# Causal mask inside the row maximum on VectorE in place of a mask matmul on TensorE

## What was changed

The mask matmul at the end of each row tile's scores, the two bfloat16 tables that it reads and their making are gone. The row maximum is now a `tensor_tensor_reduce`: it adds a float32 mask (zeros, then the triangle of -1e30 in the last 128 columns) to the scores, scales by -1, writes the negated masked scores back to PSUM and accumulates their minimum, which is the negated maximum. The exponential reads these with scale -1. The mask takes 4 KiB of each partition, so x1_group and h2T of sequence 0, chunk 0 change places, and the loads of the first two x1 groups and of W2 are issued later. The order of all other work is the same on every engine.

```diff
-        ident16 = kept("ident16", [P, P], BF16)
-        mask16 = kept("mask16", [P, P], BF16)
...
-        mask = placed("mask", late, [P, P])
+        fill = placed("fill", late, [P, P])
+        mask = placed("mask", PLACE["mask"], [P, NT * P])
...
             def load_group(f):
+                if f < 2:
+                    sp.wait_ge(scores_done, NT * (HEADS - 1))
...
             def load_w2(j):
                 if j == 0:
-                    sp.wait_ge(h2T_lo_done, KB * CHUNKS)
+                    sp.wait_ge(a_done, STEPS * (B - 1))
...
-            sp.wait_ge(mean_made, 1)
-            sp.dma_start(mask[:], t["mask"]).then_inc(mask_in, 16)
+            sp.wait_ge(mask_cleared, 1)
+            sp.dma_start(mask[:, (NT - 1) * P:], t["mask"]).then_inc(mask_in, 16)
...
-                if slot == LAST_SLOT - 30:
+                if slot == LAST_SLOT - 22:
                     load_group(0)
                     load_group(1)
...
             def scores(g, i):
                 if n == 0:
-                    pe.wait_ge(masks_made, 1)
                     pe.wait_ge(mod_done, 3)
...
-                    diagonal = end == (i + 1) * P
                     ins = three(pe, s_ps[n % 2][:, c:end], q[par][:, 0, rows_], q[par][:, 1, rows_],
-                                k[par][:, 0, c:end], k[par][:, 1, c:end], True, not diagonal)
-                    if diagonal:
-                        ins = pe.matmul(s_ps[n % 2][:, i * P:end], ident16[:], mask16[:], start=False, stop=True)
+                                k[par][:, 0, c:end], k[par][:, 1, c:end], True, True)
...
                 act.activation(probs[:, p_column(i):p_column(i + 1)], s_ps[n % 2][:, 0:width], ACT.Exp,
-                               bias=neg_max[:, par, i:i + 1], accum_out=row_sum[:, par, i:i + 1]).then_inc(exp_done, 1)
+                               bias=neg_max[:, par, i:i + 1], scale=-1.0, accum_out=row_sum[:, par, i:i + 1]).then_inc(exp_done, 1)
...
             def maxima(g, i):
-                dve.tensor_reduce(neg_max[:, g % 2, i:i + 1], s_ps[n % 2][:, 0:(i + 1) * P], AX.X, ALU.max,
-                                  negate=True).then_inc(max_done, 1)
+                if n == 0:
+                    dve.wait_ge(mask_in, 16)
+                s = s_ps[n % 2][:, 0:(i + 1) * P]
+                dve.tensor_tensor_reduce(out=s, in0=s, in1=mask[:, (NT - 1 - i) * P:], scale=-1.0, scalar=-3.0 * MASKED, op0=ALU.add,
+                                         op1=ALU.min, accum_out=neg_max[:, g % 2, i:i + 1]).then_inc(max_done, 1)
...
-            dve.wait_ge(ident_in, 16)
-            dve.wait_ge(mask_in, 16)
-            dve.wait_ge(mean_made, 1)
-            dve.tensor_copy(ident16[:], ident[:])
-            dve.tensor_copy(mask16[:], mask[:]).then_inc(masks_made, 1)
...
+            pool.memset(mask[:, 0:(NT - 1) * P], 0.0).then_inc(mask_cleared, 1)
```

More of the change, by code:

```diff
@@ L266, in build @@
         gate_steps = sem("gate_steps")
-        masks_made = sem("bf16_tables_made")
+        mask_cleared = sem("mask_cleared")
         weights_hi, weights_lo, weights_lo_pool = sem("weights_hi"), sem("weights_lo"), sem("weights_lo_pool")
@@ L1102, in _ @@
             act.wait_ge(half_set, 2)
-            act.activation(mean_of[:], mask[:], ACT.Copy).then_inc(mean_made, 1)
+            act.activation(mean_of[:], fill[:], ACT.Copy).then_inc(mean_made, 1)
             modulation(0)
@@ L1177, in _ @@
                         act.wait_ge(a_done, STEPS * (B - 1))
+                        act.wait_ge(h2T_lo_done, KB * CHUNKS)
                         combo_high(j, w2_f32[j])
@@ L1394, in h2T_low @@
                 dve.wait_ge(h2T_hi_done, f * KB + m + 1)
+                if f == 0 and m == 0:
+                    dve.wait_ge(max_done, NT * HEADS)
                 dve.tensor_tensor(h2T_lo[b % 2][c][:, m, :], xg[:, c, m, :], h2T_hi[b % 2][c][:, m, :].bitcast(F32),
@@ L1646, in _ @@
             pool.memset(minus_half[:], -0.5).then_inc(half_set, 1)
-            pool.memset(mask[:], 1.0 / D).then_inc(half_set, 1)
+            pool.memset(fill[:], 1.0 / D).then_inc(half_set, 1)
+            pool.memset(mask[:, 0:(NT - 1) * P], 0.0).then_inc(mask_cleared, 1)
             pool.wait_ge(half_set, 2)
```

## The computation

```python
h = _layernorm(x) * (1 + ca) + sa
q, k, v = h @ wq[head], h @ wk[head], h @ wv[head]      # per head; q and k go through fractional_rope
s = einsum('bhik,bhjk->bhij', q * DH**-0.5, k * DH**-0.5)
s = s - 1e+30 * less(i, j)                              # causal mask
p = softmax(s, axis=-1)
x = x + ga * (einsum('bhij,bhjv->bihv', p, v) @ wo)
h = _layernorm(x) * (1 + cb) + sb
x = x + gb * (relu(h @ W1 + b1) @ W2 + b2)
```

## Baseline

| | before |
| --- | --- |
| median of 3 runs | 2764.92 us (2763.28 to 2769.22) |
| the profiled execution | 2763.94 us, span 2762.1 us, mean granted clock of TensorE 0.989 |
| busy: PE, DVE, ACT, POOL | 96%, 60%, 45%, 46% |
| the stretch from 1000 to 1100 us (attention) | PE 97.52, DVE 69.53, ACT 61.65, POOL 74.47 us busy |
| chain that ended last, by engine | PE 86%, DVE 6%, POOL 3%, DMA 2% |

### One profiled run, no edit

One profiled execution on the slowest core, in us unless ns is written; L12 is line 12 of the kernel. 1 busy time (PEld: TensorE's weight loads), 2 busy tenths in 40 slices (PEclk: granted clock), 3 DMA queues, 4 the chain that ended last, 5 costly groups with the idle time before them and its releaser, 6 DMA issues.

```text
span 2762.1 us, 34751 instructions
## 1 busy us (share of the span) xinstructions
PE 2655.1 (96%) x12680; PEld 2177.0 (79%) x12680; DVE 1643.9 (60%) x2556; ACT 1244.3 (45%) x2251; POOL 1261.9 (46%) x801
## 2 busy tenths in 40 slices
PE   3999999999999999999889999999999899999999
PEld 1787888877888888888777888888887688888887
DVE  4454554447776767776855454454443866777776
ACT  2333333347666666665634333333333544444443
POOL 2333344459677777776556454555444310110110
PEclk7999999999999999999999999999999999999999
DMA  5887888742333333333255455555565587777775
GB/s 177 221 196 144 188 178 188 159 148 78 111 108 103 115 115 99 104 107 122 73 183 198 176 202 210 198 183 179 214 235 211 193 285 249 235 253 249 254 254 172
DMA packets 260970, 488.10 MB, mean 177 GB/s; under 512 B 45744, under 2 KB 82864, under 8 KB 260800
## 3 DMA queue, kind: packets, MB, share of 16 engines
q1 hardware_dynamic: 260800, 485.89, 56.8%
HBM read 284.35 MB, written 201.46 MB: 176 GB/s over the span
## 4 chain that ended last, share of the span: by engine, by line
PE 86%; DVE 6%; POOL 3%; DMA 2%; issue 1%; ACT 1%; SPq 1%; DVEq 0%; ACTq 0%; POOLq 0%
PE banks L324 27%; PE banks L326 27%; PE banks L325 27%; PE banks L765 4%; DVE neg_max L1291 1%; POOL probs L1579 1%; DVE pT_lo L1308 1%; PE banks L748 1%; PE banks L684 1%; DMA ln_stats<-mean_rstd 1%; POOL w_s L1637 0%; POOL w L1637 0%; DVE oT_lo L1318 0%; DMA operand<-a_operands 0%; DVE x_out L1445 0%
## 5 line engine op out<-in xcount | busy, mean ns | idle before, releaser
L1579 POOL TENSOR_SCALAR probs<-probs,inv_sum 128x512 f32<-128x512 f32 (+6 forms) x256 | 427.2, 1680 | 106.1 <-DVE inv_sum L1298 105.5
L1098 ACT ACTIVATE operand_hi<-operand 128x512 fp32r<-128x512 f32 x448 | 281.3, 634 | 324.1 <-PE banks L326 273.1
L1423 DVE TENSOR_TENSOR operand_lo<-operand,operand_hi 128x512 fp32r<-128x512 f32 x448 | 328.5, 754 | 163.0 <-ACT operand_hi L1098 160.1
L324 PE MATMUL banks<-h2T_hi,w_hi 128*128 128x512 f32 x1024 | 400.1, 391 | 5.9 <-POOL w_lo L1596 4.1
L326 PE MATMUL banks<-h2T_hi,w_lo 128*128 128x512 f32 x1024 | 400.1, 391 | 0.0
L325 PE MATMUL banks<-h2T_lo,w_hi 128*128 128x512 f32 x1024 | 400.0, 391 | 0.0
L324 PE MATMUL banks<-operand_hi,w_combo_hi 128*128 128x512 f32 x896 | 351.3, 392 | 14.6 <-DVE operand_lo L1423 14.2
L325 PE MATMUL banks<-operand_lo,w_combo_hi 128*128 128x512 f32 x896 | 349.6, 390 | 0.0
L326 PE MATMUL banks<-operand_hi,w_combo_lo 128*128 128x512 f32 x896 | 349.6, 390 | 0.0
L1075 ACT ACTIVATE a_stage<-banks,b_columns 128x512 f32<-128x512 f32 x256 | 173.3, 683 | 266.6 <-PE banks L326 250.9
L990 ACT ACTIVATE pT_hi<-banks 128x512 fp32r<-128x512 f32 (+3 forms) x384 | 187.8, 490 | 229.4 <-PE banks L765 229.1
(11 more groups left out here) (145 smaller groups left out, 5653.2 us busy)
## 6 DMA issues: line engine op xcount, KB each, us to landing
operand<-a_operands SPq DMA_DIRECT2D x224, 512.0 KB, 4.9
a_operands<-a_stage SPq DMA_DIRECT2D x64, 1024.0 KB, 4.4
a_operands<-a_stage SPq DMA_DIRECT2D x64, 768.0 KB, 3.6
qk_rows<-qk_stage SPq DMA_DIRECT2D x128, 256.0 KB, 4.1
xn<-in_x SPq DMA_DIRECT2D x16, 1024.0 KB, 6.2
xt<-in_xT SPq DMA_DIRECT2D x16, 1024.0 KB, 8.3
v_rows<-v_stage SPq DMA_DIRECT2D x64, 256.0 KB, 3.9
x_res<-in_xT SPq DMA_DIRECT2D x64, 256.0 KB, 3.0
```

Of the source, the lines that this page charges most:

```text
L324: pe.matmul(out, a_hi, b_hi, start=start, stop=False)
L1098: act.activation(op_hi[step % RINGS][:], operand[:, r % 4, step % 2, :], ACT.Copy).then_inc(op_hi_done, 1)
L1423: dve.tensor_tensor(op_lo[step % RINGS][:], operand[:, step // 2 % 4, step % 2, :], op_hi[step % RINGS][:].bitcast(F32), ALU.subtract).the ...
L1579: pool.tensor_scalar(p, p, inv_sum[:, g % 2, i:i + 1], None, ALU.mult).then_inc(norm_done, 1)
```

## Measured

Change in run time: -0.51%.

| | before | after |
| --- | --- | --- |
| median of 6 runs | 2763.42 us (2760.43 to 2769.22) | 2749.72 us (2746.08 to 2754.31) |
| span of the profiled execution | 2762.1 us | 2744.3 us |
| PE, DVE busy from 1000 to 1100 us | 97.52, 69.53 us | 97.00, 73.28 us |

The change makes the kernel 13.7 us faster: the ratio is 0.9949, with an interval of 0.9935 to 0.9962, which is 10 to 18 us. The two profiled spans differ by 17.8 us; the profiled execution of the changed kernel was its fastest.

What follows compares the result with a forecast made beforehand. TensorE, busy 97.52 of 100 us, was taken to set attention's pace. Saving 31 us minus some 14 (3 to 10 us behind the widest maximum, as much again from lost slack) nets 17 us: 2748 us, range 2732 to 2782.

Steps and rivals of the forecast that it cites:

- Each mask matmul costs TensorE 0.12 us: In TensorE's queue in attention: 0.12 us goes with each of 256 mask matmuls, 31 us in all.
- all 31 us would be on the path: On TensorE in attention: the 31 us of removed mask matmuls all count, as long as VectorE keeps up.
- The new pass runs at the rate of the old reduce: On VectorE: new row maximum pass at the old rate, 681 to 687 ns for 512 columns, plus 0.1 to 0.3 us.
- The way to a slower kernel: VectorE's pass takes two cycles, widest about 2.3 us: about 60 us lost against 31 saved, 2794 us; chance of slower 0.25.
- VectorE's added time, 0.1 to 0.3 us a pass, comes through whole behind the widest maximum, 3 to 10 us: Once per head TensorE waits for VectorE behind the widest row maximum: 32 times 0.1 to 0.3 us, 3 to 10 us lost.
- As much again, 3 to 10 us, where shorter slots turn slack into waits: In TensorE's shortened slots, slack becomes waits: as much lost again as the 3 to 10 us behind the widest maximum.
- The sum, 31 less 14: Whole kernel: 31 us of mask matmuls saved, minus some 14 us coming back, a net gain of 17 us.
- The later loads cost nothing that lasts: At the later-issued loads and the start: no lasting cost.

## Review

### Why the prediction was right, and where one term was not

The forecast was 2748 us, the measured time 2749.72, and the direction and size were right. Step by step:

- **Each mask matmul costs TensorE 0.12 us.** This held. With the matmuls put back behind row tiles 2 to 6 alone the whole gain was gone (2765.20 us, ratio 1.0004), and those five are worth 0.57 us of each head, 0.11 us each. In the trace the second matmul of the following product starts 0.24 us after the first instead of 0.35 us after the mask matmul. That all 31 us would be on the path did not hold: see the fourth point.
- **The new pass runs at the rate of the old reduce.** This held: 1232 ns for 1024 columns against 1224. The way to a slower kernel, two cycles an element, did not occur. Its 2794 us lay outside the range given, 2732 to 2782, which was too narrow beside a chance of 0.25 for a slower kernel.
- **VectorE's added time, 0.1 to 0.3 us a pass, comes through whole behind the widest maximum, 3 to 10 us.** The place held, but this term was mis-sized, and the path was another. The accumulator read is there, 142 ns in 256 records, but the next instruction starts beside it: behind the widest pass of the changed kernel, read and reciprocal both start at 1123.74, and the next low part starts at 1123.81, 1.22 us after the start of the pass; with the plain reduce it started 1.21 us after. So VectorE's queue, which the prediction had in mind, is hardly later. What is later is ScalarE's exponential, which needs the value read: with VectorE's new pass and all mask matmuls kept it starts 3.42 us behind the transposes of its tile instead of 3.36, a head grows by the same 0.06 us, and the kernel took 2766.56 us, 2.4 us over the kernel before (0.6 to 5.3). Nor is the wait for the low part right behind the widest maximum, 0.49 us, what ends last: with the maximum cut from 1.23 to 0.28 us the time stayed where it was, 2769.34 against 2768.45 us, since the exponential then started only 0.06 us sooner and a later normalisation on VectorE took 0.62 us instead of 0.49.
- **As much again, 3 to 10 us, where shorter slots turn slack into waits.** This is the term that carried the loss, and it is the main cause why 31 us of matmuls brought only some 14. The three mask matmuls behind row tiles 7, 0 and 1, 12 us in 32 heads, save almost nothing: with these three put back the kernel kept its whole gain (2750.57 us, ratio 0.9949, as with none), and a head was 0.07 us longer for 0.36 us of matmuls. By the lengths of a head, 23.98 against 23.91 us, some 9 us are swallowed there, at the upper end of the term. It does not hang on the new pass: with the reduce of before and no mask matmul at all the kernel took 2747.14 us, 17 us under the one before and not 31, and a head was 23.85 us.
- **The sum, 31 less 14.** That it came out near is in part luck, as errors met: 2 us were measured where the middle of the term for VectorE's pass was 7, 9 us where the middle of the term for slack was 7, and some 2 us were lost in the first heads, for which the sum had no term. Five matmuls a head at 0.56 us give 18 us; the spans of the two profiled executions differ by 17.8, and the medians by 13.7, with an interval of 10 to 18 us.
- **The later loads cost nothing that lasts.** This held: the loads of the first x1 groups are issued at 1319.4 us in the changed kernel and first read at 1330.5, with no wait for them there; attention's first row maximum starts at 575.9 us against 575.8.

The stretch in which the scores of tiles 7, 0 and 1 lie, from the transposes of tile 7's slot to those of the output slot, takes 6.1 us with or without the three mask matmuls. What holds it lies outside TensorE and starts at VectorE's widest maximum: in the kernel before, in the changed one and with either half of the change alone, the exponential behind that maximum starts 3.29 to 3.42 us into the stretch, and the stretch ends 2.77 or 2.78 us later. Only the matmul behind tile 7 is ahead of it: with the reduce of before, all three gone made the stretch 0.07 us shorter (6.06 us), and the new pass costs 0.06 us of it. The matmul behind tile 0 was followed by a wait, which grew from 0.49 to 0.61 us when it left.

Two chains lead from the maximum to the end of the stretch: the exponential, its row sum, the reciprocal, VectorE's normalisation of half the tile, the low part of the next chunk and TensorE's product; and GpSimd's normalisation of tile 6, which ends 0.06 us before the transposes that wait for it. The order of the links is read from the kernel and the timelines, and which chain ends last there is open. With shorter links at the head (widest maximum 0.28 us, exponential over 128 columns, the output's parts one slot later) GpSimd's pass ended 1 us sooner, but the stretch did not shrink, since the half normalisation then stretched from 0.49 us to 0.76 and 0.86 and ended 0.28 and 0.29 us behind a pass of GpSimd. Only with that normalisation cut as well did the stretch fall, to 5.52 us, a head from 23.90 to 23.37 us, and the time by some 16 us, to 2734.90 us.

The first four heads gained nothing, for a second, smaller loss: from the widest maximum of head 0 to that of head 3 the kernel before took 60.31 us and the changed one 60.91. There the wait of the transposes for GpSimd's normalisation rose from 0.6 to 2.9 us. The new pass is not the reason, as with it and all mask matmuls this part took 60.36 us, and with the reduce of before and no mask matmul 60.83. With three or five of the matmuls put back it took 60.94 and 61.00. What makes it so stays open.

### What to carry to other kernels

Price work that leaves the bounding engine place by place, not as count times cost: an engine that is 97% busy, as TensorE here, can still have in every period a stretch whose length another chain sets, and what is saved in that stretch is lost. Measure the period and its parts from the starts of a recurring instruction; the wait table showed 4 us more of waiting for VectorE where the lengths of the parts showed 9 us lost. And put back parts of a change by place as well as by kind: three matmuls back, and then the other five, told more than either half of the change.

### What was not expected of the hardware

- An accumulator read of VectorE has a record of 142 ns but delays the next instruction by about 0.01 us: the low part behind it starts 1.22 us after the start of the widest pass, against 1.21 without a read. ScalarE's exponential, which needs the value, starts 0.06 us later. The Trainium skill, in "VectorE: DVE Perf Modes", § Two Vector instructions with no wait between them, counts such an operation as two instructions; the trace agrees, and shows their overlap.
- VectorE's float32 `tensor_scalar` of 512 columns takes 0.49 us in the kernel before and the changed one, and 0.62, 0.71, 0.76 or 0.86 us where it starts near the end of a GpSimd pass: in the four traces with such a duration it ended 0.28 or 0.29 us behind that pass. With one column it takes 0.21 us, so 0.28 us is also what the other 511 columns cost. The Trainium skill, in "SBUF — State Buffer", § SBUF: two separate sides, has the port pair of the two engines held for its whole instruction by whichever starts first, a VectorE instruction in a 2-port perf mode or a GpSimd one, while the other waits. If the normalisation runs in such a mode, these four durations agree. The kernel before and the changed one do not: in the former a GpSimd pass of 896 columns runs from 1110.78 for 2.58 us, the same VectorE instruction starts in the middle of it, at 1112.09, and takes 0.49 us. By that rule it would have waited until 1113.36. No run here explains the difference.
